# Gathering node rows instead of relation rows in a four-layer graph network, with the node update inside the edge loop

**Profile.** One profiled execution on the slowest core, in us unless ns is written; L12 is line 12 of the kernel. 1 busy time (PEld: TensorE's weight loads), 2 busy tenths in 40 slices (PEclk: granted clock), 3 DMA queues, 4 the chain that ended last, 5 costly groups with the idle time before them and its releaser, 6 DMA issues. The chain is left out here.

```text
span 5410.0 us, 52668 instructions
## 1 busy us (share of the span) xinstructions
PE 3038.9 (56%) x15318; PEld 2730.4 (50%) x15318; DVE 2585.1 (48%) x5263; ACT 1434.6 (27%) x3810; POOL 3186.2 (59%) x3360
## 2 busy tenths in 40 slices
PE   2566667666377677677753233333332576666665
PEld 2465556566366666666622232223222566565665
DVE  2344444455377777777773121111112355454555
ACT  0001010011388888888652000000000011111111
POOL 4666666663566666666114666666664666666662
PEclk7566666556688888888876566666565555555666
DMA  4333333332333333333023111111112333333331
GB/s 116 82 96 98 105 96 99 101 99 66 97 101 103 102 102 102 102 102 102 14 121 116 44 49 51 48 51 49 48 51 64 82 101 94 100 98 93 97 98 52
DMA packets 249589, 458.49 MB, mean 85 GB/s; under 512 B 105256, under 2 KB 147498, under 8 KB 249290
## 3 DMA queue, kind: packets, MB, share of 16 engines
q0 software_dynamic: 119808, 280.51, 20.1%
q1 hardware_dynamic: 129482, 174.48, 9.9%
HBM read 411.70 MB, written 43.03 MB: 84 GB/s over the span
## 5 line engine op out<-in xcount | busy, mean ns | idle before, releaser
L881 POOL DMA_INDIRECT rows<-gat_table,src_i x1664 | 1572.6, 945 | 856.9 <-issue 479.6
L1569 POOL DMA_INDIRECT rows<-mlp_table,src_i x832 | 786.2, 945 | 513.5 <-issue 309.4
L1299 POOL DMA_INDIRECT rows<-rel_table,rel_i x832 | 785.0, 943 | 444.9 <-issue 298.3
L1160 PEld LDWEIGHTS p_adc<-adw,hot_t 128*128 128x128 f32 x3328 | 667.0, 306 | 282.0 <-DVE hot_t L919 204.2
L1160 PE MATMUL p_adc<-adw,hot_t 128*128 128x8 f32 x3328 | 665.3, 338 | 238.2 <-DVE hot_t L919 172.2
L1168 PE MATMUL p_sum<-rows,hot 128*128 128x133 f32 x3328 | 777.5, 422 | 35.2 <-issue 20.6
L1168 PEld LDWEIGHTS p_sum<-rows,hot 128*128 128x128 f32 x3328 | 727.4, 322 | 39.1 <-issue 22.2
L1458 PE MATMUL p_sum<-hot,rows 128*128 128x128 f32 x1664 | 309.0, 352 | 718.6 <-issue 394.5
L1730 PE MATMUL p_sum<-hot,rows 128*128 128x128 f32 x3328 | 511.9, 326 | 337.2 <-issue 295.6
L1730 PEld LDWEIGHTS p_sum<-hot,rows 128*128 128x128 f32 x3328 | 491.7, 238 | 378.8 <-issue 332.1
L1458 PEld LDWEIGHTS p_sum<-hot,rows 128*128 128x128 f32 x1664 | 284.5, 261 | 743.8 <-issue 431.9
(11 more groups left out here) (259 smaller groups left out, 3871.0 us busy)
## 6 DMA issues: line engine op xcount, KB each, us to landing
drow<-in_dst_rows SPq DMA_DIRECT2D x208, 512.0 KB
rows<-gat_table,src_i POOLq DMA_INDIRECT x1664
rel_table<-tab SPq DMA_DIRECT2D x49, 512.0 KB, 2.6
rows<-mlp_table,src_i POOLq DMA_INDIRECT x832
eat<-in_edge_t SPq DMA_DIRECT2D x104, 128.0 KB
rows<-rel_table,rel_i POOLq DMA_INDIRECT x832
mlp_table<-tab SPq DMA_DIRECT2D x11, 512.0 KB
gat_table<-tab SPq DMA_DIRECT2D x7, 479.5 KB, 4.5
```

The source lines that it names most:

```text
L881: pool.indirect_dma_start(out=rows[:, n % RING, t, :], out_offset=None, in_=net.gat_table[:, :], in_offset=bass.IndirectOffsetOnAxis(ap=ne ...
L1160: end = nc.tensor.matmul(p_adc[k][:, t, 0:2 * H], hot_t[:, k, t * P:(t + 1) * P], adw[:, half, :], start=True, stop=True)
L1299: pool.indirect_dma_start(out=rows[:, n % RING, t, :], out_offset=None, in_=net.rel_table[:, :], in_offset=bass.IndirectOffsetOnAxis(ap=ne ...
L1569: pool.indirect_dma_start(out=rows[:, n % RING, t, :], out_offset=None, in_=net.mlp_table[:, :], in_offset=bass.IndirectOffsetOnAxis(ap=ne ...
```

**Old kernel.**

| what | value |
|---|---|
| time, median of three | 5405.91 us (5402.98 to 5413.14) |
| the profiled execution | 5411.89 us, span 5410.0 us |
| GpSimd busy | 3186.2 us (59%) |
| TensorE busy | 3038.9 us (56%) |
| VectorE busy | 2585.1 us (48%) |
| ScalarE busy | 1434.6 us (27%) |
| DMA moved | 458.49 MB, mean 85 GB/s |

**Computes.**

```python
def _L1_gnn_ref(x, edge_index, edge_attr, W1, b1, g1, be1, W2, b2, Wu, bu, gu, beu):
    row, col = (edge_index[0], edge_index[1])
    h = jnp.concatenate([x[row], edge_attr], axis=-1) @ W1 + b1
    h = jax.nn.gelu(_layernorm(h, g1, be1), approximate=False)
    agg = jax.ops.segment_sum(h @ W2 + b2, col, num_segments=x.shape[0])
    u = jnp.concatenate([x, agg], axis=-1) @ Wu + bu
    u = jax.nn.gelu(_layernorm(u, gu, beu), approximate=False)
    return u + x

def _L2_gnn_ref(h, W, bias_term, gate_weight, gate_bias, loop_weight, src, dst, rel):
    loop_message = h @ loop_weight
    xw = jnp.einsum('ni,rio->rno', h, W)            # 8 relations
    msg = xw[rel, src] + bias_term[rel]
    gate = jax.nn.sigmoid(jnp.sum(msg * gate_weight[..., 0][rel], axis=-1) + gate_bias[rel, 0])
    agg = jax.ops.segment_sum(msg * gate[:, None], dst, num_segments=n_nodes)
    return jax.nn.relu(agg + loop_message)

x = _layernorm(x + _L0_gnn_ref(x, ...))   # attention
x = _layernorm(x + _L1_gnn_ref(x, ...))   # edge MLP
x = _layernorm(x + _L2_gnn_ref(x, ...))   # relations
x = _layernorm(x + _L3_gnn_ref(x, ...))   # attention
```

**Patch.**

`mlp_finish` and `rel_tables` are gone. The node update of the edge MLP is cut into pieces per unit and runs in the loop of `mlp_pass`; it ends by storing one line per node: 127 features, a one, and eight gate logits (136 floats). The one carries the bias. The weights that this needs are prepared in the first attention pass (`lay_ground`), which also lays out the ring's columns. `rel_pass` gathers these lines, takes from each the logit of the edge's relation, and makes for each tile of 128 edges one product whose 128 columns are 8 relations by 16 consecutive destinations, with the gate as the value of the one-hot. VectorE adds each tile's product into a ring of 1,536 destinations for every relation, and each unit is multiplied with the eight relation weights once. Three smaller things in `mlp_pass`: ScalarE takes four of the eight one-hots instead of three, it takes the square roots of two groups at once, and the edge product is handed over in quarters.

```diff
# build
         gat_pass(net, 0)
         mlp_pass(net)
-        mlp_finish(net)
-        rel_tables(net)
         rel_pass(net)
...
# mlp_pass: GpSimd and the lags of the groups
-                drive(sh, [(one_hot, 0), (pre, 0), (add, 3), (scale, 1)], [])
+                drive(sh, [(one_hot, 0), (pre, 0), (add, 4), (scale_rows, 2)], pieces)
-                drive(sh, [(one_hot, 0), (square, 0), (gelu, 1)], [])
+                drive(sh, [(one_hot, 0), (square, 0)], pieces, [(gelu, 2)])
-                drive(sh, [(edges, 0), (add_up, 2)], [])
+                drive(sh, [(edges, 0), (add_up, 3)], pieces(True))
...
# mlp_pass, VectorE: two of its five pieces for a unit
+            def join(unit):
+                m, k = unit.tiles, unit.u % 2
+                dve.wait_ge(s.node_product, unit.u + 1)
+                for t in range(m):
+                    nc.vector.scalar_tensor_tensor(o[:, k, t, :], ground.w2u[:, 2, :], net.degree[:, unit.first + t:unit.first + t + 1], p_node[:, t, :], ALU.mult, ALU.add)
+                dve.drain().then_inc(s.joined, 1)
+                nc.vector.memset(net.acc[:, :, columns(unit)], 0.0)
+                unit_moments(nc, six[:, k, :, :], o[:, k, :, :], m)
...
+            def affine_nodes(unit):
+                m, some = unit.tiles, o[:, unit.u % 2, 0:unit.tiles, :]
+                dve.wait_ge(s.normed, unit.u + 1)
+                nc.vector.tensor_tensor(some, some, over_tiles(p_keep[:, 1, :], m, F), ALU.mult)
+                dve.drain()
+                nc.vector.tensor_tensor(some, some, over_tiles(p_keep[:, 2, :], m, F), ALU.add)
+                dve.drain().then_inc(s.affined, 1)
...
# mlp_pass, SyncE
+            def store(unit):
+                sp.wait_ge(s.logged, unit.u + 1)
+                sp.dma_start(table[:, tiles_of(unit), :], line[:, unit.u % 2, 0:unit.tiles, :]).then_inc(stored[unit.u % 2], 16)
...
# rel_pass, GpSimd
-                wait(pool, s.summed, n - RING + 1)
+                wait(pool, s.summed, 2 * (n - RING + 1))
-                        out=rows[:, n % RING, t, :], out_offset=None, in_=net.rel_table[:, :],
-                        in_offset=bass.IndirectOffsetOnAxis(ap=net.rel_i[:, n, t:t + 1], axis=0),
+                        out=rows[:, n % RING, t, :], out_offset=None, in_=net.node_table[:, :],
+                        in_offset=bass.IndirectOffsetOnAxis(ap=net.src_i[:, n, t:t + 1], axis=0),
...
# rel_pass, VectorE
-            def one_hot(n):
-                wait(dve, s.summed, n - HALF + 1)
-                nc.vector.tensor_tensor(hot[:, n % HALF, :, :], tiled(net.reld[:, n, :], T, P), over_tiles(p_iota[:, :], T, P), ALU.is_equal).then_inc(s.onehot, 1)
+            def choose_logit(k, given, of):
+                nc.vector.tensor_tensor(kinds[:, k, :, :], tiled(of, T, R), over_tiles(net.iota_row[:, 0:R], T, R), ALU.is_equal)
+                dve.drain()
+                nc.vector.tensor_tensor(chosen[:, k, :, :], given, kinds[:, k, :, :], ALU.mult)
+                dve.drain()
+                nc.vector.tensor_reduce(logit[:, k, :], chosen[:, k, :, :], AX.X, ALU.add).then_inc(s.chosen, 1)
+            def weigh(n):
+                dve.wait_ge(s.gated, n + 1)
+                wait(dve, s.summed, 2 * (n - HALF + 1))
+                for t in range(T):
+                    end = nc.vector.tensor_scalar(hot[:, n % HALF, t, :], p_iota[:, :], relc[:, n, t:t + 1], gate[:, n % 2, t:t + 1], ALU.is_equal, ALU.mult)
+                end.then_inc(s.onehot, 1)
             def add(n):
-                first = window(dve, net, n)
-                dve.wait_ge(s.summed, n + 1)
-                part = net.acc[:, 0, bass.ds(first, P)]
-                nc.vector.tensor_tensor(part, part, p_sum[n % 2][:, 0:P], ALU.add)
-                dve.drain().then_inc(s.added, 1)
+                _, at = nc.values_load_multi_w_load_instructions(ring_i[0:1, n * T:(n + 1) * T], engines=[mybir.EngineType.DVE], min_val=0, max_val=LAP - 1)
+                for t in range(T):
+                    half, j = t // (T // 2), t % (T // 2)
+                    if j == 0:
+                        dve.wait_ge(s.summed, 2 * n + half + 1)
+                    part = ring[:, :, bass.ds(at[t], REACH)]
+                    nc.vector.tensor_tensor(part, part, p_sum[(2 * n + half) % 3][:, j, :].rearrange("p (r n) -> p r n", r=R), ALU.add)
+                    end = dve.drain()
+                    if j == T // 2 - 1:
+                        end.then_inc(s.added, 1)
...
-                drive(sh, [(one_hot, 0), (add, 1)], pieces)
+                drive(sh, [(choose, 0), (weigh, 1), (add, REL_ADD)],
+                      [(fold, 2), (residual, 4), (factors, 5), (zero, REL_ZERO), (evacuate, 8)])
...
# rel_pass, TensorE
-                    end = nc.tensor.matmul(p_sum[n % 2][:, 0:P], rows[:, n % RING, t, :], hot[:, n % HALF, t, :], start=(t == 0), stop=(t == T - 1))
+                    end = nc.tensor.matmul(p_sum[(2 * n + half) % 3][:, j, :], rows[:, n % RING, t, 0:F], hot[:, n % HALF, t, :], start=True, stop=True)
...
+                    for r in range(R):
+                        nc.tensor.matmul(pu[:, t, :], ring[:, r, first:first + P], w[:, r, :], start=(r == 0), stop=False)
+                    end = nc.tensor.matmul(pu[:, t, :], xt[:, t, :], lw[:, :], start=False, stop=True)
```

More of the change, by code:

```diff
@@ L33 @@
 GE = T * P
-HOT_ON_ACT = 3
+HOT_ON_ACT = 4
 RING = 8
 HALF = 4
+HOTS = 5
 UNIT = 4
@@ L87, in least_bases, with most_bases @@
     return need
+def most_bases(sh):
+    most = np.zeros((sh.NG, T), np.float32)
+    for n in range(sh.NG):
+        kept = [unit.first for unit in sh.units if unit.at + REL_ZERO >= n + REL_ADD]
+        most[n, :] = (kept[0] if kept else sh.NT) * P + LAP - REACH
+    return most.reshape(-1)
 def wait(eng, sem, value):
@@ L207, in one_tile @@
     return buf[:, bass.ds(t, 1), :].rearrange("p t f -> p (t f)")
[L210 to L265, removed]
 def prepare(net):
@@ L1056, in _ @@
+            nc.vector.tensor_copy(p_iota, net.iota_row[:, :])
+            if not last:
+                nc.vector.memset(ground.w1e[:, :, :], 0.0)
+                nc.vector.memset(wlast, 0.0)
+                nc.vector.memset(gate_b[:, :], 0.0)
+                dve.drain().then_inc(s.ground_zero, 1)
             dve.wait_ge(s.weights_in, 16 * LOADS)
@@ L1227, in _, with ring_view, laps_begun, begins_lap @@
                 pe.wait_ge(s.w_done, 1)
-            pick(pe, net, fast, slow)
+            pick(pe, net, fast, slow, net.fits)
+def ring_view(net):
+    return net.acc[:, :, :].rearrange("p b n -> p (b n)")[:, 0:R * (LAP + REACH)].rearrange("p (r n) -> p r n", r=R)
+def laps_begun(sh, unit):
+    last = unit.first + unit.tiles - 1
+    return last * P // LAP
+def begins_lap(unit):
+    return any((unit.first + t) * P % LAP == 0 and unit.first + t > 0 for t in range(unit.tiles))
+def ring_columns(unit):
+    spans = []
+    for t in range(unit.first, unit.first + unit.tiles):
+        first = t * P % LAP
+        if spans and spans[-1][1] == first:
+            spans[-1][1] = first + P
+        else:
+            spans.append([first, first + P])
+    return [slice(b, e) for b, e in spans]
 def rel_pass(net):
     nc, sh, a = net.nc, net.sh, net.ins
-    names = ["always", "weights_in", "onehot", "summed", "added", "index_in", "pool_passed", "sp_passed", "dve_passed", "act_passed", "pe_passed",
+    names = ["always", "weights_in", "wlast_zero", "w_ready", "chosen", "gated", "onehot", "summed", "added", "folded", "index_in", "pool_passed", "sp_passed", "dve_passed", "act_passed", "pe_passed",
+             "sums_copied", "turned",
              "x_turned", "xt_ready", "node_product", "variance", "rooted", "factors", "normed", "new_turned", "new_ready", "tab_product",
@@ L1240, in rel_pass @@
         dsts = s.sb("dsts", [P, T], I32)
+        kind = s.sb("kind", [P, T], I32)
         reld = s.sb("reld", [P, T])
-        rows = s.sb("rows", [P, RING, T, F])
+        part_gate = s.sb("part_gate", [P, T])
+        sums = s.sb("sums", [P, P])
+        rows = s.sb("rows", [P, RING, T, LINE])
         hot = s.sb("hot", [P, HALF, T, P])
+        typ = s.sb("typ", [P, sh.NG, T], I32)
+        relc = s.sb("relc", [P, sh.NG, T])
+        ring_i = s.sb("ring_i", [1, sh.NG * T], I32)
+        kinds = s.sb("kinds", [P, 2, T, R])
+        chosen = s.sb("chosen", [P, 2, T, R])
+        logit = s.sb("logit", [P, 2, T])
+        gate = s.sb("gate", [P, 2, T])
+        w = s.sb("w", [P, R, F])
+        wlast = s.sb("wlast", [P, R, F])
         lw = s.sb("lw", [P, F])
@@ L1256, in rel_pass @@
         zeros = s.sb("zeros", [P, 2 * H])
-        p_sum = [s.ps(f"p_sum{k}", [P, 512]) for k in range(2)]
+        p_sum = [s.ps(f"p_sum{k}", [P, T // 2, P]) for k in range(3)]
         p_iota = s.ps("p_iota", [P, P])
@@ L1335, in residual, with fold @@
+            def fold(unit):
+                if not begins_lap(unit):
+                    return
```

(154 more changed lines are left out.)

688 lines of the change are left out of this document (329 added, 359 removed).

**Forecast.** The prediction took the gathers' landing to pace both rewritten loops. From 5406 us it took 240 for removed stages and added 45 (tail), 20 (collisions) and 45 (relation pass): 5276 us, likeliest 5260, range 5180 to 5390 us.

**Effect.** Run time went up by 1.2%.

The changed kernel is slower: 5470.20 us (median of 7, 5456.26 to 5478.80) against 5404.45 us (8 runs), ratio 1.0117, 95% interval 1.0103 to 1.0132. The profiled executions have spans of 5461.3 and 5410.0 us. GpSimd's timeline shows where the 51.3 us between them went, since its first and last gather mark each pass. The rows are start, duration, what it was, and the idle time ahead of it.

What follows compares the result with a forecast made beforehand.

Steps and rivals of the forecast that it cites:

- The stages between the passes: Between edge MLP and relation pass: two node stages, during which no gather runs, are removed, saving about 240 us.
- their tail: End of the edge MLP: the last unit passes 14 stages from its sums to its stored lines, estimated 45 us.
- the landing of their gathers: Edge MLP and relation pass: gathers' landing sets the pace, 11.7 and 11.4 us for a group of eight.
- 9.5 us a group: Relation pass: VectorE's work rises from about 2 to 9.5 us a group, staying below the gathers' 11.4 us.
- 45 us for the body and the drain: Relation pass: allowance of 45 us added for the loop body and a longer drain.
- 20 us of collisions: Edge MLP: unit work adds some 1.4 us of VectorE to a group and should fit; 20 us allowed for collisions.
- The strongest way to the other side: Relation pass: short serial VectorE steps take 14 us a group, losing 270 us, about 5485 us; slower overall given 0.13.

**Why the prediction was wrong.**

The prediction was 5260 us, faster; the kernel came out 66 us slower. The main cause is that the relation pass went from 9.8 to 55.3 VectorE instructions for a group of 1,024 edges, most of them short, and its gathers then took 1288 us instead of 1174 us, with 48 us more of drain behind them. With six of a group's eight ring additions and the loads of their columns left out, the gathers took 1211 us: 77 of the 115 us. Leaving out only the bounds checks on the eight ring columns that a group loads, 16 instructions without any arithmetic, brought the whole from 5470.2 to 5395.4 us, 0.22% faster than the kernel before, which took 5408.3 us beside it. That one item is larger than the measured loss.

- *The stages between the passes are worth 240 us, and their tail gives back 45.* Right, though the relation pass of before began at 2887.7 us and not at 2882. From the last gather of the edge MLP to the first of the relation pass it took 309.6 us before and 112.5 us after: 197 us gained, 195 forecast.
- *Both loops are paced by the landing of their gathers, so what is added beside them fits.* This is the step that failed. In the trace of before, a gather's last completion write mostly starts 2.1 to 3.4 us after its issue, in every pass; in the edge MLP a group is first used some 50 us after its last gather was issued. GpSimd waited because the ring of eight groups was full: all its 96 waits in the edge MLP, and its 29 of more than 0.5 us in the relation pass, end within 0.3 us of the event by which TensorE reports a group as summed. The profile calls most of them "remote"; in the edge MLP that event comes 7 us (median) after the recorded start of the product that raises it. With the same gathers, the changed relation pass took 1288 us as it is, 1211 us with six of eight ring additions and the column loads left out, and 1186 us with seven of eight relation products left out as well (this last one on a slower chip). The idle shares of 20% in VectorE and ScalarE were not all free time: run in a row behind the loop, the node update's pieces cost 189 us there; woven into it, they lengthened it by 62 us.
- *In the relation pass VectorE needs 9.5 us a group, below the 11.4 us of the gathers; 45 us for the body and the drain.* The arithmetic was about right: a group without unit work takes some 8 us, with 2.6 us for its eight one-hots in a row and 289 ns for an addition, as expected. Missing were the stretches in which VectorE's instructions come in steps of 0.70 us, 347 us in the pass and its lead-in, and the waits for a unit's products on TensorE, up to 7.9 us, which steps of the same length drew out (15 us for a unit instead of 8.5). A group took 12.4 us on average, and body and drain cost 163 us instead of 45.
- *The unit work in the edge MLP costs 20 us of collisions.* It costs 73 us with all that was changed in that loop; with the pieces moved behind the loop the gathers took 1224 instead of 1286 us. A unit lengthens two periods of 11.7 us by some 6 us together, and no later period is shorter.
- *The strongest way to the other side: short serial VectorE steps of 14 us a group, 5485 us.* It named what happened, short serial steps of VectorE, but its nearness to 5470 us is partly chance: the step is 12.4 us, so the pass lost 115 us and not 270, and the drain and the edge MLP's loop made up most of the rest. Its weight was too low because the row of idle time was read as slack.

Neither half pays for itself as it stands: with the old relation tables and relation pass put back behind the new edge MLP the kernel took 5437.7 us (1.0045 of before, 1.0030 to 1.0061), with the relation pass back at 1174 us; the new relation pass in their place adds 33 us.

That the slow stretches are the loading of code is not shown, and the trace speaks against the transfers themselves. The stretches go with the density of VectorE's stream: 35 of them with 55.3 instructions a group, 15 with 40.6, one with 21.3, none with 9.8. But steps of 0.70 us stand in other streams as well: in TensorE's, where the 72 matmul instructions of a unit took 15 us (median) instead of the 8.5 us of an undisturbed one, and 24 us with VectorE's additions left out; and in SyncE's in the first attention pass of the kernel before, where it executes about eight instructions a group and 61 of its register instructions took about 0.70 us, which take 0.02 to 0.15 us (median) as a rule. VectorE's code came in packets of 8 KB, one for every 128 of its instructions and 0.3 to 0.7 us long, and only about a quarter of the stretches, which mostly last 10 to 14 us, hold such a packet. The page's instruction queues moved 218 packets of 8 KB and 135 of 16 KB, against 171 and 128 before. The Trainium skill, "Runtime: NRT & Kernel Launch", section "Instruction fetch mechanics", says that an engine's code is refilled in blocks of 16 KiB while it runs, and that crossing a block is mostly hidden. This trace differs in the size for VectorE, 8 KB, and shows nothing against "hidden". What the steps are stays open, and so does whether the recording of the trace has a part in them.

**What to carry to other kernels.**

Before work is laid into a loop's idle time, find what frees the buffer that the idle engine waits for: a ring that is always full means that a chain of consumers sets the pace, and time that a piece adds to that chain is not won back (here 6 us for each unit). Count the instructions of an in-order engine and not only their busy time: register loads, their checks, drains and waits appear in no busy share. When one addition for a group becomes eight at addresses read at run time, look at the safety checks on the addresses first: here they cost 75 us, more than the 66 us that the kernel lost. And when one stream is made thinner, look at what the next engine does with the time: with six of eight additions left out here, TensorE's products for a unit went from 15 to 24 us.

**What the hardware showed that was not expected.**

- A stream of some 55 VectorE instructions in 12.4 us meets stretches, mostly 10 to 14 us long, in which they come in steps of 0.70 us; the same engine with 21 a group met one in the whole pass. TensorE's matmuls meet steps of 0.70 us and its multiples too: 72 of them for a unit took 8.5 us undisturbed, 15 us (median) in the changed pass, and 24 us when VectorE had those 21.
- An indirect gather of 128 rows costs GpSimd 1.25 us from one issue to the next, in all passes and for rows of 512 to 1024 bytes, and its completion writes start some 2 us after its issue.
